# Second expert stage of a two-layer mixture-of-experts kernel: sends that add onto the residual in memory, and an output copied from there

## The edit

The two choices of a token now name the same row of `ybuf`, and each send adds to what is there. Before the sends, SyncE stores the residual stream to `ybuf`, in eight pieces during attention. Since a token's two experts differ, two sends of one expert never meet at a row; a send waits for all sends of the tile two before, and for those of the tile just before where the expert changes (a new part of the table, 0 or 32, says where). `finish` is gone: when all sends have landed, SyncE and ScalarE each copy two quarters of `ybuf` to the output, memory to memory. Three semaphores of the first layer become one.

```diff
@@ def table_vector / new function
+CHANGE = 2 * ETILES + E
+def table_changes(w, dve):
+    m, v = w.m, w.m.nc.vector
+    dve.wait_ge(w.tabled, 1)
+    c = Chain(m, dve, w.link, 0)
+    c.base = w.link_end
+    c(v.tensor_tensor(w.val[:, 1:, 0], w.expert[:, 1:], w.expert[:, 0:ETILES - 1], ALU.not_equal))
+    v.tensor_scalar(m.table[:, CHANGE + 1:CHANGE + ETILES], w.val[:, 1:, 0], 32.0, None, ALU.mult).then_inc(w.tabled, 1)
+    dve.wait_ge(w.tabled, 2)
...
@@ new function, in place of send_rows in experts1
+def add_rows(m, pool, n, b, i, ready, out, to, sent):
+    q = b % OB
+    if not first(n):
+        change = pool.value_load(m.table[0:1, bass.ds(n + CHANGE, 1)], min_val=0, max_val=32)
+        two_ago, one_ago = (b - 2) % EB, (b - 1) % EB
+        if not (isinstance(n, int) and n < 2):
+            hold(m, pool, sent[two_ago % OB], sent_before(1, two_ago, i if b >= 2 else i - 1) + 32)
+        pool.wait_ge(sent[one_ago % OB], sent_before(1, one_ago, i if b >= 1 else i - 1) + change)
+        pool.sem_inc(m.passed, 1)
+    hold(m, pool, ready, n + 1)
+    for a in range(2):
+        pool.indirect_dma_start(
+            out=m.ybuf, out_offset=bass.IndirectOffsetOnAxis(ap=to[q][:, a:a + 1], axis=0),
+            in_=out[q][:, a, :], in_offset=None, compute_op=ALU.add).then_inc(sent[q], 16)
...
@@ def attention, SyncE
+                def residual(n):
+                    sp.wait_ge(post.joined, n + 1)
+                    sp.dma_start(m.ybuf[n * GW:(n + 1) * GW, :].rearrange("(t p) c -> p t c", p=P),
+                                 m.X[:, n * GT:(n + 1) * GT, :]).then_inc(prefilled, 16)
...
+                    if k >= 6 and k % 2 == 0:
+                        residual(k // 2 - 3)
+                for n in range(PAIRS // 2 - 3, GROUPS):
+                    residual(n)
                 table_sync(tiles, sp)
@@ def attention, VectorE
+                tokens = m.const[:, C_TOK:C_TOK + SEQS * TOPK].rearrange("p (s k) -> p s k", k=TOPK)[:, :, 0:1]
+                ins = nc.vector.tensor_scalar(m.ids[:], bc(tokens, P, SEQS, TOPK), 0.5, None, ALU.mult)
...
                 table_vector(tiles, dve)
+                table_changes(tiles, dve)
@@ def experts1
+COPIES = 2
+PART = TOK // (2 * COPIES)
...
+            def copy_out(engine, side):
+                for b in range(OB):
+                    engine.wait_ge(st[b], 2 * 32 * uses(b, OB))
+                for c in range(COPIES):
+                    mine = slice((COPIES * side + c) * PART, (COPIES * side + c + 1) * PART)
+                    engine.dma_start(whole[mine, :].rearrange("(a b) c -> a (b c)", a=P),
+                                     m.ybuf[mine, :].rearrange("(a b) c -> a (b c)", a=P)).then_inc(copied_out, 16)
...
+                copy_out(sp, 0)
+                sp.wait_ge(copied_out, 16 * 2 * COPIES)
@@ experts1, GpSimd
+                pool.wait_ge(m.prefilled, 16 * GROUPS)
                 for n, b, i in rounds(pool, ETILES, EB, head=EB, tail=EB - 1):
-                    send_rows(m, pool, n, b % OB, evac, out, parts.to, st)
-                for b in range(OB):
-                    pool.wait_ge(st[b], 2 * 32 * uses(b, OB))
+                    add_rows(m, pool, n, b, i, evac, out, parts.to, st)
@@ experts1, ScalarE
                 weigh(ETILES - 1, (ETILES - 1) % EB)
+                copy_out(act, 1)
@@ def build
-        experts1(m, d)
-        finish(m, d, out)
+        experts1(m, d, out)
```

More of the change, by code:

```diff
@@ L176, in allocate @@
     m.tail = m.sb("tail", [P, 2 * E, 2, ROW])
-    m.table = m.sb("table", [P, 2 * ETILES + E], I32)
+    m.table = m.sb("table", [P, 3 * ETILES + E], I32)
     m.styles = m.sb("styles", [P, SEQS])
@@ L396, in table_vector @@
     dve.wait_ge(w.indexed, GROUPS)
-    v.tensor_copy(m.table[:, 2 * ETILES:], m.base[:, 0:E]).then_inc(w.ended, 1)
+    v.tensor_copy(m.table[:, 2 * ETILES:2 * ETILES + E], m.base[:, 0:E]).then_inc(w.ended, 1)
     v.memset(w.one[:], 1.0)
@@ L420, in table_vector @@
     c(v.tensor_copy(m.base[:], regs))
+    w.link_end = c.count
+CHANGE = 2 * ETILES + E
[7 more added lines that the diff above has]
+    dve.wait_ge(w.tabled, 2)
 def later_loads(m, d, sp, xT, rest_ld, x_ld):
@@ L472, in layer0 @@
             "style_ld", "first_ld", "next_ld", "shared_ld", "rest_ld", "x_ld")
-        (squared, pe_st, pe_dc, pe_gb, gb_copied, summed, rooted, cleared, newton) = m.sems(
-            "squared", "pe_st", "pe_dc", "pe_gb", "gb_copied", "summed", "rooted", "set_cleared", "newton")
+        (squared, pe_set, gb_copied, summed, rooted, cleared, newton) = m.sems(
+            "squared", "pe_set", "gb_copied", "summed", "rooted", "set_cleared", "newton")
         (scaled, projected, biased, clipped, nat, nat_copied, up_a, up_b, silu, gated, down,
@@ L561, in _ @@
                 nc.vector.tensor_tensor(sq[:], WT[:], WT[:], ALU.mult).then_inc(squared, 1)
-                dve.wait_ge(pe_st, 1)
+                dve.wait_ge(pe_set, 1)
                 c(nc.vector.tensor_scalar(m.styles[:], psO[:, 0:SEQS], float(1 / np.sqrt(COND)),
@@ L566, in _ @@
                 scale(0)
-                dve.wait_ge(pe_dc, 1)
+                dve.wait_ge(pe_set, 2)
                 nc.vector.tensor_scalar(dsum[:], psB[:, 0, 0:SEQS], 1e-8, None, ALU.add).then_inc(summed, 1)
@@ L585, in _ @@
                 choose(0)
-                dve.wait_ge(pe_gb, 1)
+                dve.wait_ge(pe_set, 3)
                 nc.vector.tensor_copy(m.gbrow[:], psA[0:SEQS, 1, 0:2 * DOWN + 2 * P]).then_inc(gb_copied, 1)
@@ L706, in _ @@
                 pe.wait_ge(style_ld, STYLE_LOADS)
-                nc.tensor.matmul(psO[:, 0:SEQS], affT[:], condT[:], start=True, stop=True).then_inc(pe_st, 1)
+                nc.tensor.matmul(psO[:, 0:SEQS], affT[:], condT[:], start=True, stop=True).then_inc(pe_set, 1)
                 pe.wait_ge(squared, 2)
-                nc.tensor.matmul(psB[:, 0, 0:SEQS], sq[:], ssq[:], start=True, stop=True).then_inc(pe_dc, 1)
+                nc.tensor.matmul(psB[:, 0, 0:SEQS], sq[:], ssq[:], start=True, stop=True).then_inc(pe_set, 1)
                 project(0)
@@ L712, in _ @@
                 nc.tensor.matmul(psA[0:SEQS, 1, 0:2 * DOWN + 2 * P], condT[:], gb[:], start=True,
-                                 stop=True).then_inc(pe_gb, 1)
+                                 stop=True).then_inc(pe_set, 1)
                 natural(0)
@@ L949, in fetch_rows @@
         "(t p k) c -> p t k c", p=P, k=TOPK)).then_inc(came[b], 16)
[L952 to L989, removed]
 PAIR_BUFFERS = 3
@@ L1467, in attention @@
         zeroed = m.sem("a_zeroed")
+        m.prefilled = prefilled = m.sem("a_prefilled")
         post = Post(m, ctx, psW, psM)
@@ L1587, in _ @@
                 for g in range(HG):
-                    ins = nc.vector.tensor_copy(selr[:, g, :], bc(m.const[:, C_SEL + g:C_SEL + g + 1], P, P))
+                    nc.vector.tensor_copy(selr[:, g, :], bc(m.const[:, C_SEL + g:C_SEL + g + 1], P, P))
+                tokens = m.const[:, C_TOK:C_TOK + SEQS * TOPK].rearrange("p (s k) -> p s k", k=TOPK)[:, :, 0:1]
+                ins = nc.vector.tensor_scalar(m.ids[:], bc(tokens, P, SEQS, TOPK), 0.5, None, ALU.mult)
                 ins.then_inc(cleared, 1)
@@ L1801, in _, with experts1 @@
                         post_natural(post, pe, scaling, post.natural_banks)
-def experts1(m, d):
+COPIES = 2
+PART = TOK // (2 * COPIES)
+def experts1(m, d, out_rows):
     nc = m.nc
@@ L1823, in experts1 @@
             "e1_turned", "e1_up_a", "e1_up_b", "e1_relu_a", "e1_relu_b", "e1_down", "e1_weighed", "e1_evac")
+        copied_out = m.sem("copied_out")
+        whole = out_rows.rearrange("s p c -> (s p) c")
         parts = Split(m, ctx, 1, WIDE, ld, xs, wb, psT, turned, up_b, st)
```

## What the kernel has to compute

```python
def _L1_ffn_ref(x, ...):
    ...
    x = x + o @ w_o + b_o                       # attention, then the residual stream
    h = _layernorm(x, ln2_g, ln2_b).reshape(B * S, D)
    logits = h @ gate_w + gate_b                # 8 experts
    topv, topi = jax.lax.top_k(logits, TOPK)    # TOPK = 2
    gw = jax.nn.softmax(topv, axis=-1)
    ew = jnp.sum(jax.nn.one_hot(topi, E, dtype=h.dtype) * gw[..., None], axis=1)
    hid = jax.nn.relu(jnp.einsum('td,edf->etf', h, W1) + b1[:, None, :])
    out_e = jnp.einsum('etf,efd->etd', hid, W2) + b2[:, None, :]
    moe = jnp.einsum('etd,te->td', out_e, ew)
    return x + moe.reshape(B, S, D)
```

## Where the time went without the edit

| What | Value |
|---|---|
| median of three runs | 829.56 us |
| the profiled execution's own time | 819.21 us, span 817.2 us |
| granted TensorE clock, mean | 0.906 |
| busy: TensorE, VectorE, ScalarE, GpSimd | 620.0, 472.1, 382.0, 446.2 us |
| first loads of the second expert stage | 637.28 us |
| first send, last send of that stage | 654.90 us, 793.15 us |
| sends of that stage (two a tile) | 78, mean 1029 ns of GpSimd |
| sends of two tiles in the middle start at | 706.94 and 710.38 us |
| first load of `finish` | 795.89 us |

### One profiled run, no edit

The page is one execution under the profiler, slowest core; times in us unless marked ns, Lnnn a source line. Parts: engine busy times, 40 slices in busy tenths (PEclk is TensorE's granted clock), DMA queues, the critical chain, the costliest instruction groups (busy, mean ns, idle before and its releaser), DMA issues. The chain is left out here.

```text
span 817.2 us, 17946 instructions
## 1 busy us (share of the span) xinstructions
PE 620.0 (76%) x5634; PEld 493.2 (60%) x5634; DVE 472.1 (58%) x1470; ACT 382.0 (47%) x830; POOL 446.2 (55%) x588
## 2 busy tenths in 40 slices
PE   5879771977878458754999999999961499998950
PEld 2545541877867445532776667666641499998850
DVE  3454523654554268965576677566634378876645
ACT  3333410544444224333778777776741255654420
POOL 1756560455555666818354766876667055654450
PEclk9999995999999859995999999999995599999995
DMA  7911115656566245872443535353405787887519
GB/s 231 202 40 46 37 46 119 182 145 169 147 165 176 60 123 156 224 239 58 80 112 81 122 81 127 90 123 87 94 31 101 238 253 230 249 249 222 162 39 309
DMA packets 97978, 115.24 MB, mean 141 GB/s; under 512 B 16144, under 2 KB 77616, under 8 KB 97776
## 3 DMA queue, kind: packets, MB, share of 16 engines
q1 hardware_dynamic: 82368, 92.36, 42.5%
q0 software_dynamic: 9088, 18.76, 7.2%
q10 hardware_dynamic: 6448, 3.20, 1.6%
HBM read 80.75 MB, written 33.53 MB: 140 GB/s over the span
## 5 line engine op out<-in xcount | busy, mean ns | idle before, releaser
L341 POOL DMA_INDIRECT dispatch_rows<-row,index x128 | 126.7, 990 | 73.2 <-DVE index L322 39.6
L1570 DVE TENSOR_REDUCE mneg<-ps 128x4 f32<-128x512 f32 x128 | 87.1, 683 | 77.6 <-PE ps L1704 75.0
L825 POOL DMA_INDIRECT expert_rows<-fo,to x78 | 80.3, 1029 | 81.6 <-DVE fo L1877 56.6
L825 POOL DMA_INDIRECT expert_rows<-eo,to x78 | 75.4, 967 | 86.2 <-ACT eo L918 65.1
L1655 ACT ACTIVATE prob<-ps 128x512 f32<-128x512 f32 x128 | 75.8, 593 | 51.4 <-PE ps L1716 48.5
L798 DVE CAST xh<-psT 128x256 fp32r<-128x256 f32 x78 | 32.8, 421 | 97.9 <-PE psT L766 52.9
L816 PE MATMUL psA<-xh,wh 128*128 128x256 f32 (+1 forms) x234 | 74.0, 316 | 10.4 <-DVE xl L802 8.7
L1866 PE MATMUL psO<-wb,fh 128*128 128x128 f32 x624 | 76.2, 275 | 1.4 <-issue 1.4
L1704 PE MATMUL ps<-km,qp 96*128 96x512 f32 x128 | 63.8, 505 | 15.5 <-POOL km L1508 11.5
L1866 PEld LDWEIGHTS psO<-wb,fh 128*128 128x128 f32 x624 | 73.1, 192 | 1.8 <-ACT fh L1923 0.9
L1648 ACT ACTIVATE km<-kp,const 96x512 fp32r<-96x512 f32 x96 | 68.0, 716 | 11.0 <-PEq L1045 5.5
(11 more groups left out here) (193 smaller groups left out, 1491.9 us busy)
## 6 DMA issues: line engine op xcount, KB each, us to landing
wb<-in_W1b SPq DMA_DIRECT2D x39, 578.0 KB
w<-in_W SPq DMA_DIRECT2D x39, 304.0 KB
qk_parts<-qk SPq DMA_DIRECT2D x8, 1024.0 KB, 5.0
qp<-qk_parts SPq DMA_DIRECT2D x48, 128.0 KB
kp<-qk_parts SPq DMA_DIRECT2D x48, 128.0 KB
qm<-qk_parts SPq DMA_DIRECT2D x192, 32.0 KB
xs<-dispatch_rows SPq DMA_DIRECT2D x39, 130.0 KB
xt<-dispatch_rows SPq DMA_DIRECT2D x39, 130.0 KB
```

What stands on the lines that cost most here:

```text
L341: pool.indirect_dma_start(out=m.xbuf, out_offset=bass.IndirectOffsetOnAxis(ap=r.index[b][:, c:c + 1], axis=0), in_=r.row[b][:, c // TOPK, ...
L825: pool.indirect_dma_start(out=m.ybuf, out_offset=bass.IndirectOffsetOnAxis(ap=to[b][:, a:a + 1], axis=0), in_=out[b][:, a, :], in_offset=N ...
L1570: nc.vector.tensor_reduce(mneg[s % 2][:, g, :], ps1[:, g % 2, :].rearrange("p (j k) -> p j k", j=4), AX_X, ALU.max, negate=True).then_inc( ...
```

## Timing with the edit

New time over old: 1.0421, so slower.

The changed kernel takes 860.67 us (median of 10 runs, 857.79 to 867.6) against 826.24 us (10 runs, 823.25 to 832.97) for the kernel before: a ratio of 1.0421, 95% interval 1.0381 to 1.0462. It is slower by 34 us. The profiled executions have spans of 852.8 and 817.2 us.

A forecast was written before the change was run, and what follows sets the result against it. In the expert stage, TensorE (busy all 20 us of a window) and DMA (84% busy) were taken as close limits. End -12.8, adding +8 and order +5 sum to about 0: 829 us, range 813 to 852.

The forecast's parts named there:

- The end: Serial tail after the last send: a 2.1 MB copy replaces the finishing stage, 8.5 us for 21.3, giving 12.8 us.
- The adding: Expert stage: adding sends also read 131 KB per tile, 16 us if DMA alone set the pace; half taken, 8 us.
- The order: GpSimd's added waits in the expert stage, mostly hidden by four output buffers and late loads; put at 5 us.
- The single wait: GpSimd waiting for the tile before at a change of expert: 2 to 3 us, at about eight changes.
- the slower case of the forecast: Adding sends land late, waiting two tiles back sets 4.0 us a tile: about 850 us; chance of over 1% slower 0.32.
- The work beside attention: The prefill and the change table lie beside other work; no term in the sum.

## Looking back

### Why the prediction was wrong

The forecast was 829 us, no change, within 813 to 852; measured were 860.67 us, 34 us above the kernel before, outside the range.

**The main cause of the slowdown is GpSimd.** An adding send takes it 1.56 us in place of 0.96, which with the 0.30 us between sends makes 3.72 us a tile, more than the 3.44 us in which tiles came. GpSimd has become the engine that sets the pace, and from then on each of its waits for sends to land is time of the kernel. From the first send to the end of the last, the kernel before took 139.2 us; with adding alone, unordered, 152.4, of which GpSimd's sends and the gaps behind them are 149.0; with adding and ordering, 177.6. The 25.2 us between the last two are the order's, most of it in the seven waits where the expert changes, which come to 26.1 us in the changed kernel. With overwriting sends, the order kept and a 0.61 us copy on GpSimd ahead of every send, the kernel took 845.96 us and its sends 167.6: of the 38.4 us by which the sends stretched, 28.4 appear without any adding, with the DMA engines 66% busy in the middle of the stage (95% with adding alone).

Point by point:

- **The end: right.** It was put at 8.5 us in place of 21.3; it took 9.5. The copy of 2.1 MB gave back 11.8 us where 12.8 were forecast, and that is all that the change gained.
- **The adding: the wrong term.** It was priced by the bytes that it reads, 131 KB a tile at 248 GB/s, and put at 8 us. That the instruction itself might take GpSimd longer was not considered. Adding alone took the kernel to 840.96 us (ratio 1.0133) and stretched the sends by 13.2 us; GpSimd's own sends and gaps come to 149.0 of the 152.4 us, 9.8 above the whole of the old 139.2, and 3.4 are waits. Plain sends with the 0.61 us copies ahead of them stretched the sends by 7.7 us (834.23 us), but that kernel is weak evidence, as the copies filled VectorE too. Nor were bytes the measure of the DMA work: the same 4.99 MB needed 10956 packets in place of 2430 and 49.4 us of all DMA engines in place of 13.9. What this work costs by itself, beyond GpSimd's time, no run separates.
- **The order: the step that failed most.** It was put at 5 us, with "the four output buffers and late loads hide most of it". On top of adding it took five times that, 25.2 us. The single wait was put at 2 to 3 us at about eight changes, 16 to 24 us; it was 2.5 to 5.2 us at each of seven, 26.1 in all. So the size of the waits was missed by a little, and what failed was the hiding: buffers let other engines run on while GpSimd has slack to catch up, and at 3.72 us a tile it had none. Even with plain sends, where it had slack, the order stretched the sends by 15.6 us (154.8 in place of 139.2), for a reason that stays open. With waits at the changes alone the kernel took 854.23 us, so the wait for the tile two back is worth about 6 us; as the sole pace-setter, at 4.0 us a tile, as the slower case of the forecast (about 850 us) had it, it was not the cause.
- **The work beside attention: nearly right.** It was put at nothing. The stores of the residual stream hold up SyncE, and a fill of 1.06 MB that stood behind them was issued at 626.1 us in place of 577.4; the second stage then began 8.6 us after the last dispatch send in place of 5.1. With the fill moved ahead the distance was 4.6 us. Whether the kernel's time falls by it was not settled by one run of 861.01 us.

Together, -11.8 (end), +13.2 (adding), +25.2 (order on top of adding) and +3.6 (start) make +30.2 against 34.4 measured. The four terms come from single traces and the 34.4 from medians; the rest is within the scatter of traces, up to about 11 us in where a stage begins.

The Trainium skill, in "DMA: Bandwidth & Descriptors", section "SWDGE vs HWDGE vs iDMA", says that accumulating during a DMA is for GpSimd's software-written descriptors only. No run here tried another engine. The same page of the Trainium skill, in "Rules for kernel authors", says that an accumulate beside another access of the same bytes must wait for the earlier DMA's semaphore, since what lands in between is lost. No run here shows the loss, since none left the order out where rows meet.

What stays open: with the order kept and plain sends, where GpSimd is not full, the kernel took 834.46 us, and its stage ran from the start in pairs of tiles of 8.6 us, which the kernel before shows only between 737 and 767 us. Its waits don't explain it. In the changed kernel GpSimd's own account closes without it (123.2 us of sends, 77 gaps of 0.30 us and some 31 us of longer waits make the 177.6).

### What to carry to other kernels

Before an operation is moved into a DMA that adds, price the instruction of the engine that issues it, not only its bytes: add up the instruction and the gap behind it per tile, and compare the sum with the tile's period. An engine at 2.5 of 3.44 us looks idle and has room for 0.9 us, not for two times 0.6. Ask also how much slack the engine that waits has: with GpSimd kept full by copies ahead of plain sends, 19.2 us of ordering waits made the sends 20.7 us longer, and the ring of four buffers behind it didn't help. Slack alone is no promise either: with plain sends the order still stretched the sends by 15.6 us.

### What the runs showed of the hardware that was not expected

- An indirect send of 128 rows of 512 bytes took GpSimd 1552 ns at least and 1557 in the median of 78 when it added, and 952 and 958 ns when it overwrote: the second and the first expert stage of one execution of the kernel with adding alone.
- The adding sends' packets were far smaller: 4.99 MB in 10956 packets (456 bytes each) in place of 2430 (2054 bytes), at 3.6 times the DMA engines' time.
- Where little else ran, adding sends landed as soon as plain ones: from the end of the last send's instruction to the next issue behind it were 1.85 us in the changed kernel and 1.79 before. Under load, at a change of expert, that distance was up to 5.18 us.
- A GpSimd copy of 128x512 values ahead of each send made VectorE's instructions longer while VectorE worked beside it: 710 in place of 342 ns and 1057 in place of 680 ns in the median, and VectorE was busy for all of the windows from 680 to 780 us. A stand-in for one engine's time can take another's.
- TensorE's granted clock in the changed kernel was 0.83 in the window where it was busy for 13.79 of 20 us, and 1.00 in those where it was busy for 16.77 and 18.92. As a mean of the levels 2.4 GHz (1.0) and 1.2 GHz (0.5), 0.83 would be a third of the window at 1.2 GHz, on top of the wait itself.
